# Gate weights of an expert mixture repeated by DMA through DRAM, and the gate's turn moved within the step

## The edit

The weights are turned so that the two halves of a group stand on partitions 0 and 64 (`turn_summed`, in a bank of its own, `GT`), and are scaled as they are placed, in FP32. The sync engine then writes them to a scratch in DRAM (two transfers a group) and reads them back with every row repeated over 64 partitions (four transfers). `spread` and `copy_weights` are gone. The turn of the weights moves from expert 7 to expert 5 of TensorE's step, and their placing from after chunk 17 to after chunk 13 of ScalarE's. VectorE's order changes, and its loop has two steps per turn.

```diff
@@ -970,8 +970,9 @@
-    def __init__(self, k, phase, experts, weight_scale, softmax_first, weights, bias, rev):
+    def __init__(self, k, phase, experts, weight_scale, softmax_first, weights, bias, rev, summed=False):
         self.k, self.nc, self.E, self.by, self.soft = k, k.nc, experts, weight_scale, softmax_first
+        self.low_at = D if summed else experts
         self.w, self.bias, self.rev = weights, k.c(bias), k.c(rev)
         s = [T, GB, experts]
         (self.logits, self.less, self.equal, self.first, self.exps, self.left, self.less2, self.equal2, self.second,
@@ -982,7 +983,7 @@
             k.sb(f"{phase}_{name}", [T, GB]) for name in (
                 "top", "rank", "top2", "rank2", "gap", "half_tanh", "total", "inverse"))
         self.parts = k.sb(f"{phase}_parts", [T, GB, 128], F16)
-        self.wt = k.sb(f"{phase}_wt", [128, 2, N], F16)
+        self.wt = k.sb(f"{phase}_wt", [128, 2, N // 2]) if summed else k.sb(f"{phase}_wt", [128, 2, N], F16)
         (self.s_log, self.s_dve, self.s_act, self.s_pool, self.s_tr, self.s_wt, self.s_zero) = (
             k.sem(f"{phase}_g_" + n) for n in ("logits", "chain", "acted", "weighed", "turned", "placed", "zeroed"))
         self.OPS = 15 if softmax_first else 12
@@ -1120,7 +1121,7 @@
         wait(pool, self.s_tr, g)
         v.tensor_tensor(self.parts[:, :, 0:E], self.either[:, :, :], self.tilt[:, :, :], ALU.add).then_inc(self.s_pool, 1)
         pool.wait_ge(self.s_pool, at + 5)
-        v.tensor_tensor(self.parts[:, :, E:2 * E], self.dense[:, :, :], self.parts[:, :, 0:E], ALU.subtract).then_inc(self.s_pool, 1)
+        v.tensor_tensor(self.parts[:, :, self.low_at:self.low_at + E], self.dense[:, :, :], self.parts[:, :, 0:E], ALU.subtract).then_inc(self.s_pool, 1)
     def turn(self, pe, g, out):
         pe.wait_ge(self.s_pool, self.POOLS * g + self.POOLS)
@@ -1130,6 +1131,20 @@
                                              start=True, stop=True)
         last.then_inc(self.s_tr, 1)
+    def turn_summed(self, pe, g, out):
+        pe.wait_ge(self.s_pool, self.POOLS * g + self.POOLS)
+        for j in range(2):
+            for m, part in enumerate(halves()):
+                for s, half in enumerate(halves()):
+                    last = self.nc.tensor.matmul(out[half, j * T:(j + 1) * T], self.parts[:, 2 * s + j, part],
+                                                 self.k.ch("identh")[0:T, 0:T], start=m == 0, stop=m == 1)
+        last.then_inc(self.s_tr, 1)
+    def place_summed(self, act, g, p, turned):
+        act.wait_ge(self.s_tr, g + 1)
+        self.nc.scalar.activation(self.wt[:, p, :], turned, ACT.Copy, scale=0.5).then_inc(self.s_wt, 1)
     def place(self, act, g, p, turned):
         act.wait_ge(self.s_tr, g + 1)
         self.nc.scalar.activation(self.wt[:, p, :].rearrange("p (b t) -> p b t", b=GB), turned, ACT.Copy).then_inc(self.s_wt, 1)
@@ -1139,7 +1154,7 @@
     return ap.rearrange("p (b t) -> p b t", b=GB)
-def mix_experts(k):
+def mix_experts(k, scratch):
@@ -1150,27 +1165,48 @@
     with ExitStack() as ctx:
         k.ctx = ctx
         n = k.norms["e"]
-        gate = Gate(k, "e", E0, WS0, False, (k.hi["g0w"], k.lo["g0w"]), "g0b", "rev0")
+        gate = Gate(k, "e", E0, WS0, False, (k.hi["g0w"], k.lo["g0w"]), "g0b", "rev0", summed=True)
         RING, AHEAD, PAIRS, HALF = 8, 4, E0 // 2, N // 2
         xt = k.sb("e_xt", [128, 2, N + OVER], F16)
         hid = k.sb("e_hidden", [128, RING, N])
-        ws = k.sb("e_weights", [128, 2, 2, HALF])
+        ws = k.sb("e_weights", [128, 2, E0, HALF])
         part = k.sb("e_weighed", [128, 2, HALF])
         acc = k.sb("e_sum", [128, 2, HALF])
         yt = k.sb("e_yt", [128, 2, HALF + OVER])
-        HB, YB, WB, XB = 0, 4, 6, 7
+        HB, YB, GT, XB = 0, 4, 6, 7
         bank = k.bank
-        s_xt, s_h, s_g, s_wb, s_ws, s_y, s_part, s_acc, s_yt, s_ytr = (k.sem("e_" + x) for x in (
-            "x_columns", "hidden", "gelus", "weights_spread", "weights_copied", "chunks_added", "experts_weighed",
+        s_xt, s_h, s_g, s_put, s_y, s_part, s_acc, s_yt, s_ytr = (k.sem("e_" + x) for x in (
+            "x_columns", "hidden", "gelus", "weights_put", "chunks_added", "experts_weighed",
             "experts_added", "outputs_summed", "outputs_turned"))
+        s_got = [k.sem(f"e_weights_spread{h}") for h in range(2)]
         block = ctx.enter_context(nc.Block())
         w2 = k.c("w2").rearrange("p (c e) -> p c e", c=CH)
         b1, b2 = k.c("b1"), k.c("b2")
-        sel = k.ch("sel0").rearrange("p (e m) -> p e m", e=E0)
         def of_pair(b):
             return bank[b][:, 0:N].rearrange("p (e n) -> p e n", e=2)
+        @block.sync
+        def _(sp):
+            def steps(g, p):
+                sp.wait_ge(gate.s_wt, g + 1)
+                for h in range(2):
+                    wait(sp, s_got[h], 32 * g)
+                for s in range(2):
+                    sp.dma_start(scratch[p, s, :, :], gate.wt[s * D:s * D + E0, p, :]).then_inc(s_put, 16)
+                sp.wait_ge(s_put, 32 * g + 32)
+                wait(sp, s_part, E0 * (g - 1))
+                for h in range(2):
+                    for s in range(2):
+                        row = bass.AP(tensor=scratch.tensor, offset=((p * 2 + s) * E0 + h * PAIRS) * HALF,
+                                      ap=[[0, D], [1, PAIRS * HALF]])
+                        sp.dma_start(ws[s * D:(s + 1) * D, p, h * PAIRS:(h + 1) * PAIRS, :].rearrange("p e n -> p (e n)"),
+                                     row).then_inc(s_got[h], 16)
+            for g in range(NG):
+                steps(g, g % 2)
         @block.tensor
         def _(pe):
@@ -1188,19 +1224,6 @@
                                                 start=m == 0, stop=m == 1)
                 last.then_inc(s_h, 1)
-            def spread(g, p, j):
-                if not exists(g):
-                    return
-                if j == 0:
-                    pe.wait_ge(gate.s_wt, g + 1)
-
-                wait(pe, s_ws, PAIRS * g + j)
-                for e in range(2):
-                    for s in range(2):
-                        last = nc.tensor.matmul(of_pair(WB)[s * D:(s + 1) * D, e, :], sel[:, 2 * j + e, 0:D],
-                                                gate.wt[:, p, s * HALF:(s + 1) * HALF], start=True, stop=True)
-                last.then_inc(s_wb, 1)
-
             def second(g, c):
                 if not exists(g):
                     return
@@ -1220,11 +1243,9 @@
                 pe.wait_ge(s_yt, g + 1)
                 if exists(g + 2):
-                    pe.wait_ge(gate.s_dve, gate.OPS * (g + 2) + 1)
-                elif exists(g + 1):
-                    pe.wait_ge(gate.s_wt, g + 2)
+                    pe.wait_ge(s_xt, g + 3)
                 else:
-                    pe.wait_ge(n.added, g)
+                    wait(pe, n.added, g)
                 for b in range(2):
                     for t in halves():
                         last = nc.tensor.matmul(bank[XB][t, b * 128:(b + 1) * 128], yt[:, p, b * T:b * T + 128][:, t],
@@ -1234,30 +1255,21 @@
             def steps(i, p):
                 q = 1 - p
                 for e in range(E0):
-                    if e == 7 and exists(i + 1):
-
-                        if exists(i + 2):
-                            pe.wait_ge(s_xt, i + 3)
-                        else:
-                            pe.wait_ge(n.added, i)
-                        gate.turn(pe, i + 1, bank[XB])
+                    if e == 5 and exists(i + 1):
+                        gate.turn_summed(pe, i + 1, bank[GT])
                     for c in (2 * e + AHEAD, 2 * e + AHEAD + 1):
                         first(*((i, p, c) if c < CH else (i + 1, q, c - CH)))
                     if e == 0 and exists(i + 1):
                         pe.wait_ge(s_xt, i + 2)
                         wait(pe, gate.s_wt, i + 1)
-                        gate.multiply(pe, i + 1, xt[:, q, :], bank[XB])
+                        gate.multiply(pe, i + 1, xt[:, q, :], bank[GT])
                     if e == 2:
                         turn_outputs(i - 1, q)
                     if e == 5 and exists(i + 2):
-                        if isinstance(i, int) and i < 1 and exists(i + 1):
-                            pe.wait_ge(gate.s_dve, gate.OPS * (i + 1) + 1)
                         wait(pe, n.added, i)
                         n.turn_by_halves(pe, i + 2, p, bank[XB])
-                    if e % 2 == 0:
-                        spread(i, p, e // 2)
                     second(i, 2 * e)
                     second(i, 2 * e + 1)
@@ -1287,10 +1299,10 @@
                         wait(act, s_h, CH * (i + 1))
                         wait(act, gate.s_log, i + 1)
                         nc.scalar.activation(columns_of(xt[:, p, 0:N]), k.columns(XB), ACT.Copy).then_inc(s_xt, 1)
-                    if c == 17 and exists(i + 1):
-
-                        wait(act, s_wb, PAIRS * i)
-                        gate.place(act, i + 1, q, k.columns(XB))
```

(49 more changed lines are left out.)

## What the kernel has to compute

```python
gate_logits = xf @ Wg + bg
top_w, top_i = jax.lax.top_k(gate_logits, TOP_K)          # 2 of E = 8
top_w = jax.nn.softmax(top_w, axis=-1)
w_dense = jnp.sum(jax.nn.one_hot(top_i, E) * top_w[..., None], axis=1)
for e in range(E):                                         # D = 64, hidden 256
    h = jax.nn.gelu(xf @ W1[e] + b1[e], approximate=False)
    out = out + w_dense[:, e:e + 1] * (h @ W2[e] + b2[e])
```

## Where the time went without the edit

| what | value |
|---|---|
| time, median of three | 1132.11 us (1127.93 to 1134.23) |
| the profiled execution: time, and its span | 1132.01 us, 1130.2 us |
| first and last gelu of the expert layer start at | 348.5 and 743.3 us |
| busy in 400 to 700 us | TensorE 286.3, VectorE 257.8, ScalarE 217.3, GpSimd 87.8 us |
| granted TensorE clock in 400 to 700 us | 1.00 |
| L1200, four repeating products: start, and start of what follows | 507.34 and 507.50 us |
| L1319, copy of repeated weights: start, and start of what follows | 503.19 and 503.64 us |
| wait of the second copy in that step | 0.22 us |
| VectorE at L283 idle on "issue" in 360 to 735 us | 13.9 us in 5 times |
| gate products at L1000 start, around one of these | 524.88 and 540.14 us |

### Profiler output for the unedited kernel

How to read it: one execution, slowest core, us unless ns; L and a number is a source line. 1 busy time by engine, 2 the same in 40 slices (tenths; PEclk the granted TensorE clock), 3 DMA queues, 4 the chain that set the end, 5 groups by cost and what they waited for, 6 DMA issues and landing times. The chain is left out here.

```text
span 1130.2 us, 39648 instructions
## 1 busy us (share of the span) xinstructions
PE 967.3 (86%) x12226; PEld 701.0 (62%) x12226; DVE 959.0 (85%) x3520; ACT 755.0 (67%) x1939; POOL 546.3 (48%) x979
## 2 busy tenths in 40 slices
PE   2788878888867998999999999987777789999997
PEld 1355445544446997777778788866666546666664
DVE  1888999999976897898988799869999968888894
ACT  1577877778865776776767677744444457777774
POOL 1777888888852232222322232325555534544551
PEclk8699999999987999999999999979999989999999
DMA  5700000000000000000000000000000000000000
GB/s 198 245 6 6 1 1 0 0 0 0 1 1 2 2 1 1 1 1 1 1 1 1 1 1 1 2 2 1 0 0 0 1 5 16 14 16 13 14 18 18
DMA packets 6749, 16.85 MB, mean 15 GB/s; under 512 B 2630, under 2 KB 5606, under 8 KB 5862
## 3 DMA queue, kind: packets, MB, share of 16 engines
q1 hardware_dynamic: 6080, 15.67, 4.1%
q10 hardware_dynamic: 576, 0.13, 0.1%
HBM read 12.22 MB, written 3.05 MB: 14 GB/s over the span
## 5 line engine op out<-in xcount | busy, mean ns | idle before, releaser
L1275 ACT ACTIVATE e_hidden<-bank,consts 128x372 f32<-128x372 f32 x512 | 262.7, 569 | 74.4 <-PE bank L1186 70.6
L1213 PE MATMUL bank<-e_hidden,consts 128*64 128x186 f32 x2048 | 205.9, 322 | 4.1 <-DVE e_sum L1333 4.1
L1186 PE MATMUL bank<-e_xt,w_hi 128*64 128x372 f16 x1024 | 167.0, 324 | 0.0
L1186 PE MATMUL bank<-e_xt,w_lo 128*64 128x372 f16 x1024 | 166.7, 323 | 0.0
L1213 PEld LDWEIGHTS bank<-e_hidden,consts 128*64 128x64 f32 x2048 | 136.4, 137 | 18.0 <-DVE e_sum L1333 5.2
L258 POOL TENSOR_TENSOR var_eps<-variances,eps 93x4 f32<-93x4 f32 x128 | 28.2, 220 | 231.8 <-DVE variances L246 224.4
L262 POOL TENSOR_TENSOR rstd<-var_eps,neghalf 93x4 f32<-93x4 f32 x128 | 129.0, 1008 | 10.0
L313 POOL TENSOR_TENSOR norm_parts<-normed,norm_parts 93x256 f16<-93x256 f32 x128 | 86.7, 677 | 72.7 <-DVE norm_parts L295 70.8
L832 POOL TENSOR_TENSOR a_kmask<-a_k,consts 128x752 f32<-128x752 f32 x64 | 91.5, 1451 | 21.3 <-ACT a_k L733 20.7
L220 DVE BATCH_NORM_STATS2 stats<-residual 93x6 f32 (+1 forms) x512 | 83.9, 209 | 19.0 <-DMA residual<-tokens 18.7
L841 POOL TENSOR_TENSOR a_e<-a_e,a_rsum 128x512 f32<-128x512 f32 (+1 forms) x96 | 89.8, 950 | 11.5 <-DVE a_rsum L909 11.5
(11 more groups left out here) (216 smaller groups left out, 2748.2 us busy)
## 6 DMA issues: line engine op xcount, KB each, us to landing
pixels<-in_x SPq DMA_DIRECT2D x4, 1536.0 KB, 8.5
out<-residual SPq DMA_DIRECT2D x32, 93.0 KB
residual<-in_txt SPq DMA_DIRECT2D x2, 1232.0 KB
consts<-in_f SPq DMA_DIRECT2D x1, 2418.5 KB, 23.5
consts<-in_f SPq DMA_DIRECT2D x1, 500.5 KB, 3.7
residual<-tokens SPq DMA_DIRECT2D x12, 32.0 KB, 2.1
consts<-in_f SPq DMA_DIRECT2D x1, 376.0 KB, 14.4
residual<-tokens ACTq DMA_DIRECT2D x4, 32.0 KB, 3.2
```

Of the source, the lines that this page charges most:

```text
L1186: last = nc.tensor.matmul(bank[HB + c % AHEAD][s * D:(s + 1) * D, 0:N], w[:, c * 128 + s * D:c * 128 + (s + 1) * D], xt[:, p, 0:N], start= ...
L1213: last = nc.tensor.matmul(of_pair(YB + j % 2)[s * D:(s + 1) * D, e, :], w2[:, c, :], hid[:, c % RING, s * HALF:(s + 1) * HALF], start=c % ...
L1275: nc.scalar.activation(hid[:, c % RING, :], bank[HB + c % AHEAD][:, 0:N], ACT.Gelu, bias=b1[:, c:c + 1], scale=1.0 / WS0).then_inc(s_g, 1)
```

## Timing with the edit

Change in run time: +1.7%.

The changed kernel takes 1149.96 us (median of four, 1148.80 to 1150.91) against 1130.87 us measured beside it: a ratio of 1.0167, 95% interval 1.0135 to 1.0199. It is slower by 19 us, and busier engines are not the reason.

A forecast was written before the change was run, and what follows sets the result against it. The prediction took the expert stage's loop of dependences, closed by the earlier turn, as the bound: 1132 us, plus 25 over 31 steps, minus 17 for VectorE's loop turns, about 1139 us, between 1112 and 1164.

The forecast's parts named there:

- its sum: Whole kernel: 1132 us before, plus 25 for longer steps, minus 17 for VectorE's loop turns, about 1139 us.
- what the shorter loop of VectorE still leaves at each loop turn: VectorE's loop in the expert stage: the forecast expected the gaps to go and counted no remainder.
- TensorE's clock: TensorE in the expert stage: the forecast's sum has no term for a change of its clock.
- The turn will wait 1.5 to 2 us: Expert stage: TensorE, turning the weights two experts earlier, waits for GpSimd some 1.5 to 2 us a step.
- The parts: Dependence loop of one step: 1.7 us gate products to logits, 6.1 to the turn, 4.8 to next gate products.
- VectorE's gaps at its loop turns: VectorE's expert loop: five turns cost 17 us and should go; if they stayed, eleven would cost 40 us more.
- The transfers will hide: Weights through DRAM: over 5 us from placed weights to first use, so the transfers should hide.
- The strongest way to the other side: Expert stage: the turn waits for nothing, TensorE's own 11.2 us a step stands, gaps vanish; about 1097 us.
- the slower outcome: Whole kernel: slower by over 0.5%, chance 0.50, against 0.27 for faster by over 0.5%.
- its own finding that the ring would set the step: Expert stage: the dependence loop through TensorE, VectorE and GpSimd closes at 12.6 us a step, 0.8 more than before.

## Review

### Why the prediction was right in its direction and wrong in its size

The main cause of the slower kernel is the earlier turn. TensorE turns the gate's weights two experts earlier, where GpSimd has not yet made them, and stands there for 1.3 to 1.9 us in nearly every step (45.6 us in 30 steps by the profile's count). This closes a ring: last weighing of a group, logits, twelve gate operations on VectorE, six on GpSimd, turn, remaining products, last weighing. It takes 12.68 us, while TensorE's own work is 11.18. With only the turn put back at expert 7, and its placing on ScalarE with it, and the weights still repeated through DRAM, the kernel took 1096.3 us: 54 us less than the changed kernel's 1150.0, and 36 us less than the 1132.5 of the kernel before measured beside it.

The step of the forecast that failed is its sum. It put two terms at nothing: what the shorter loop of VectorE still leaves at each loop turn, and TensorE's clock. They cost 6.3 and 3.3 us.

Point by point:

- *The turn will wait 1.5 to 2 us, and the step grow from 11.8 to 12.6 us.* TensorE issued nothing for 1.47 us and the step became 12.68. Over 30 steps that is 26.4 us, forecast as 25. The parts were close as well: 1.62 us from gate products to logits (forecast 1.7), 6.26 to the turn (6.1), 4.80 to the next gate products (4.8).
- *VectorE's gaps at its loop turns, where its loop starts its body again, will go with the shorter loop and give back 17 us.* This step failed in part. The long gaps went: the kernel before with only this loop shortened took 1113.3 us against 1132.5. The Trainium skill, on its page Runtime: NRT & Kernel Launch, section Instruction fetch mechanics, says that a taken branch to code which is no longer among the two pages of instructions held makes the engine wait for a fetch; the runs agree with it, since a body of four steps stood 2.75 us at its turn and one of two steps 0.31, and the queue that carries instructions moved 0.48 MB with the first and 0.26 with the second. But what is left, 0.31 and 0.22 us, was taken as nothing. In the kernel before it would have been hidden, as that same run shows by its even steps of 11.8 us. In the changed kernel VectorE is on the ring, so it counts in full: a step with a loop turn took 13.25 us where a plain one took 12.68, eleven times 0.57 us, 6.3 us.
- *TensorE's clock* was not in the sum. In two steps it fell from 2.4 GHz (granted clock 1.00) to close to 1.2 (0.53) for some 3.6 us. These steps took 14.91 us where the others with a loop turn took 13.25: 1.66 us each, 3.3 us in all. With the long gaps put back on top of the waits (the changed kernel with a loop of four steps, 1172.6 us) it fell in all five steps with a loop turn, and they took 17.6 to 19.1 us. The page TensorE: Matmul & The Clock Gate of the Trainium skill, section Part 1: The HAM clock gate, says that the throttled clock is the default and that activity releases it; the trace agrees in that from 360 to 750 us the clock fell only after such waits, and came back while TensorE was working (busy for 3.60 of the 3.60 us at the lower level).
- *The transfers will hide.* They did: by an estimate from their issue and their median time to landing (3.6 us) they had 2.8 us to spare before the first use. Even with the turn at expert 7, where VectorE waits for them 0.56 us a step, TensorE was busy for 299.86 of 300 us.
- *The strongest way to the other side, 1097 us, if the turn waited for nothing.* This is what the kernel does with the turn at expert 7: 1096.3 us. The forecast had the two outcomes and the condition between them right, and gave the slower outcome the larger chance, rightly.

The sum: 26.4 for the longer step, minus 17.7 for the five long gaps (15.3 us instead of 11.8), plus 6.3 for the short ones, plus 3.3 for the clock, is 18.3 us; the two traces differ by 17.9 us from the second step's gate products to the last's. The forecast's terms, 25 less 17, make 8. The two terms that it set to zero, 9.6 us together, are nearly all of the miss. The short gaps follow from its own finding that the ring would set the step: then nothing on the ring is hidden any more. The clock does not follow so. In the kernel before, it held its higher level (1.00 from 400 to 700 us) although TensorE stood for about 1.7 and 0.8 us at each loop turn of VectorE, as at this one:

```profile
529.65 0.66 PE L1230 MATMUL bank<-consts,e_yt 128*64 128x128 f32 x8 [1.67 <-DVE e_logits L1014]
534.02 0.85 PE L1213 MATMUL bank<-e_hidden,consts 128*64 128x186 f32 x8 [0.83 <-DVE e_sum L1333]
```

### What to carry to other kernels

Taking work off a busy engine helps only while that engine sets the step. Before moving an operation earlier, add up the ring of dependences through all engines that its inputs need, and compare it with the busiest engine's work: here 12.68 against 11.18 us. With the turn one expert later, a plain step took 11.23 us. Once a ring sets the step, recount every small delay on it, loop turns and clock among them, that was hidden before.

### What the runs showed of the hardware that was not expected

- What VectorE's loop turn costs is a matter of the body's length: it stood 2.75 us and more with four steps in the body, 0.31 us with two, in both kernels. Halving the body by itself was worth 1.7% (1113.3 against 1132.5 us).
- Waits of 1.31 us in the plain steps left TensorE's clock at its higher level. Of the eleven steps with a loop turn, which wait about 1.88 us, two went to the lower level for some 3.6 us and nine did not; the runs do not show what sets these two apart.
- Two writes of 5.8 KB to DRAM and four reads of 186 KB back in each step (some 60 GB/s on the whole) left TensorE's products as they were: a product of the experts' second layer took 0.321 us in the median before and after.
